# Normalisation on ScalarE, combination on VectorE alone, and router logits in four column parts

**Profiler page.** One profiled execution on the slowest core, in us unless ns is written; L12 is line 12 of the kernel. 1 busy time (PEld: TensorE's weight loads), 2 busy tenths in 40 slices (PEclk: granted clock), 3 DMA queues, 4 the chain that ended last, 5 costly groups with the idle time before them and its releaser, 6 DMA issues.

```text
span 1047.6 us, 13666 instructions
## 1 busy us (share of the span) xinstructions
PE 811.8 (77%) x3674; PEld 548.6 (52%) x3675; DVE 467.9 (45%) x1388; ACT 371.8 (35%) x1012; POOL 359.8 (34%) x378
## 2 busy tenths in 40 slices
PE   5998999629978989999085399916799977549980
PEld 2356777414553557777032178814577633338870
DVE  4723322175584532322556322245766665512224
ACT  3210333245523103333340055532555532015552
POOL 0372333340000742344406645552000001735554
PEclk9998999859989989999597699966899989669995
DMA  8942332330000232331921354360000000235438
GB/s 291 313 164 86 107 101 90 108 98 1 1 0 6 91 105 76 109 102 58 323 87 71 111 156 150 116 191 1 0 2 0 1 1 16 91 117 152 152 103 246
DMA packets 79776, 104.54 MB, mean 100 GB/s; under 512 B 10423, under 2 KB 68151, under 8 KB 79159
## 3 DMA queue, kind: packets, MB, share of 16 engines
q1 hardware_dynamic: 65318, 64.51, 20.1%
q0 software_dynamic: 14400, 39.34, 10.5%
HBM read 56.23 MB, written 47.58 MB: 99 GB/s over the span
## 4 chain that ended last, share of the span: by engine, by line
PE 67%; DVE 8%; POOL 7%; ACT 5%; DMA 5%; issue 5%; SPq 3%; DVEq 0%; ACTq 0%
PE bank L804 17%; PE bank L823 10%; PE bank L717 7%; POOL slot_rows L413 6%; PE bank L728 4%; PE bank L860 4%; PE bank L779 4%; PE bank L704 3%; PE bank L911 3%; PE bank L813 3%; DMA XT<-f_result_rows 3%; PE bank L685 2%; SPq L393 2%; PE bank L945 2%; PE bank L972 2%
## 5 line engine op out<-in xcount | busy, mean ns | idle before, releaser
L413 POOL DMA_INDIRECT f_result_rows<-arena x172 | 164.9, 959 | 249.7 <-ACT arena L524 239.8
L413 POOL DMA_INDIRECT slot_rows<-XN,slots x128 | 138.9, 1085 | 314.9 <-DVE slots L1146 277.1
L804 PE MATMUL bank<-w,arena 128*128 x688 | 206.9, 424 | 8.2 <-DVE arena L1235 5.9
L1243 DVE COPY arena<-bank 88x128 f32<-88x128 f32 (+1 forms) x250 | 65.2, 285 | 244.6 <-PE bank L813 244.6
L804 PEld LDWEIGHTS bank<-w,arena 128*128 128x128 f32 x688 | 131.4, 194 | 43.1 <-issue 13.1
L823 PE MATMUL bank<-w,arena 88*128 (+1 forms) x500 | 136.3, 380 | 0.0
L685 PE MATMUL bank<-ident,XN 128*128 128x128 f32 x192 | 41.8, 334 | 110.1 <-DVE XN L1064 95.8
L717 PE MATMUL bank<-XT,f_s 128*128 128x512 f32 (+1 forms) x256 | 115.9, 607 | 2.5 <-DVE arena L1194 2.5
L728 PE MATMUL bank<-f_s,arena 128*128 128x256 f32 (+1 forms) x256 | 72.7, 445 | 40.8 <-DVE X L1201 40.8
L511 ACT ACTIVATE arena<-bank 128x256 f32<-128x256 f32 x172 | 65.7, 383 | 97.3 <-PE bank L779 96.6
L685 PEld LDWEIGHTS bank<-ident,XN 128*128 128x128 f32 x192 | 24.1, 164 | 141.6 <-issue 121.8
(11 more groups left out here) (133 smaller groups left out, 1019.0 us busy)
## 6 DMA issues: line engine op xcount, KB each, us to landing
arena<-slot_rows SPq DMA_DIRECT2D x172, 128.0 KB, 2.2
XN<-f_result_rows SPq DMA_DIRECT2D x16, 512.0 KB, 6.2
XT<-f_result_rows SPq DMA_DIRECT2D x32, 256.0 KB, 6.3
slot_rows<-zeros SPq DMA_DIRECT2D x1, 6016.0 KB, 20.1
w<-in_f_w SPq DMA_DIRECT2D x1, 4096.0 KB, 14.7
w<-in_f_w SPq DMA_DIRECT2D x1, 2816.0 KB
f_result_rows<-arena POOLq DMA_INDIRECT x172, 2.6
X<-in_x SPq DMA_DIRECT2D x4, 512.0 KB, 4.6
```

The source lines that it names most:

```text
L413: pool.indirect_dma_start(out=dst, out_offset=bass.IndirectOffsetOnAxis(ap=idx, axis=0), in_=src, in_offset=None).then_inc(done.sem, 16)
L804: last = pe.matmul(bank[2 + q % 2][:, 0:2 * m.H], xsT[q % 2][:, k, :], L["w13"][:, k, bass.ds(e, 1), :], start=(k == 0), stop=(k == KD - 1))
L1243: last = dve.tensor_copy(hT[q % 2][0:kp, k, :], bank[4 + q % 2][0:kp, k * P:(k + 1) * P])
```

**Starting point.**

- time, median of 3 runs: 1048.23 us (1043.03 to 1048.94)
- profiled execution: own time: 1049.43 us
- its span: 1047.6 us
- TensorE matmul busy: 811.8 us (77%)
- VectorE busy: 467.9 us (45%)
- ScalarE busy: 371.8 us (35%)
- GpSimd busy: 359.8 us (34%)
- mean granted TensorE clock: 0.889
- share of the chain that ended last: TensorE 67%, VectorE 8%, GpSimd 7%, ScalarE 5%, DMA 5%

**Task.**

```python
# x: (4, 512, 256) float32 = 2048 tokens of 256 features
x = x + 0.5 * _L0_ffn_ref(_layernorm(x), ...)    # stage f0: 8 experts, hidden 176, shared hidden 352
x = x + _L0_attn_ref(_layernorm(x), ...)         # stage h: gated linear recurrence
x = x + 0.5 * _L0_ffn_ref(_layernorm(x), ...)    # f0
x = x + 0.5 * _L1_ffn_ref(_layernorm(x), ...)    # f1: 16 experts, hidden 128, shared hidden 128
x = x + _L1_attn_ref(_layernorm(x), ...)         # a: softmax attention, 4 heads
x = x + 0.5 * _L1_ffn_ref(_layernorm(x), ...)    # f1

def _layernorm(x, axis=-1, eps=1e-05):
    m = jnp.mean(x, axis=axis, keepdims=True)
    v = jnp.var(x, axis=axis, keepdims=True)
    return (x - m) / jnp.sqrt(v + eps)

# an ffn (f1; f0 is alike)
router_logits = x @ gate_w
scores = jax.nn.sigmoid(router_logits)
_, selected = jax.lax.top_k(scores + expert_bias[None, :], K)      # K = 2
...                                                                # weights of the two, normalised
shared = jax.nn.silu(x @ shared_gate_w) * (x @ shared_up_w) @ shared_down_w
for e in range(E):
    g, u = jnp.split(x @ experts_gate_up[e], 2, axis=-1)
    routed = routed + comb[:, e:e + 1] * (jax.nn.silu(g) * u @ experts_down[e])
return (shared + routed).reshape(b, s, h)
```

**Patch.** The normalisation moves from VectorE to ScalarE, as one activation per tile with scale 1/s and bias -m/s (the new `shift`). Both halves of the combination go to VectorE, in place of ScalarE's weighting and GpSimd's addition. The second result rows get a buffer of their own, Y2, and are loaded whole by ScalarE's queue while SyncE's queue loads the first rows. The statistics of the next group are now taken after the scales of the present one, the recurrence normalises groups 2 and 3 inside its loop, and TensorE transposes three of its four groups between the projections. Router weights are padded with zeros to 32 columns; the logits of a group's four tiles go to four 32-partition parts of one bank and come back with one transposition.

```diff
         XT = sb("XT", [P, KD, T])
         XN = sb("XN", [P, NTT, D])
+        Y2 = sb("Y2", [P, NTT, D])
         ident = sb("ident", [P, P])
...
             if n in LAYERS:
                 L = LAYERS[n]
-                order.append((n + "_router", [(L["router"], a[n + "_router"]), (L["bias"], a[n + "_bias"])]))
+                order.append((n + "_router", [(L["router"][:, :, 0:L["m"].E], a[n + "_router"]), (L["bias"], a[n + "_bias"])]))
                 order.append((n + "_shared", [(L["s1"], a[n + "_s1"]), (L["s3"], a[n + "_s3"]), (L["s2"], a[n + "_s2"])]))
...
             load_now(sp, "const")
             load_x(1)
+            sp.wait_ge(routers_set, len(LAYERS))
             load_now(sp, "f0_router")
...
                 sp.wait_ge(*s["up"](NG * len(LAYERS[s["kind"]]["m"].KS)))
                 first = y_rows[s["kind"]][0:T, :].rearrange("(g t p) d -> g p t d", g=NG, p=P)
-                second = y_rows[s["kind"]][T:2 * T, :].rearrange("(g t p) d -> g p t d", g=NG, p=P)
                 for g in range(NG):
                     sp.dma_start(XN[:, g * GT:(g + 1) * GT, :], first[g]).then_inc(s["y_in"][g].sem, 16)
-                    for k in range(KD):
-                        sp.dma_start(XT[:, k, g * GW:(g + 1) * GW].rearrange("p (t d) -> p t d", t=GT),
-                                     second[g][:, :, k * P:(k + 1) * P]).then_inc(s["y_in"][g].sem, 16)
                 if s["kind"] == "f0" and stages[n + 1]["kind"] == "f1":
...
         @block.gpsimd
         def _(pool):
+            for n in LAYERS:
+                pool.memset(LAYERS[n]["router"][:, :, :], 0.0).then_inc(routers_set, 1)
             pool.memset(epsc[:, :], EPS).then_inc(eps_set, 1)
...
                 tiles = LAYERS[s["kind"]]["m"].TILES
                 pool.wait_ge(*s["slotted"](1))
+                pool.wait_ge(*s["xn"](NTT))
                 for i in range(NTT):
...
                     pool.wait_ge(*s["r_y"](j + 1))
                     scatter(y_rows[s["kind"]], f_rows[:, j:j + 1], ys[j % R], s["y_out"][j % R])
-                pool.wait_ge(*s["shared_added"](NTT))
-                for i in range(NTT):
-                    if s["before_attention"] and i == 3 * GT:
-
-                        copy_sequence(stages[n + 1], 0)
-                        copy_sequence(stages[n + 1], 1)
-                    pool.wait_ge(*s["weighted1"](i + 1))
-                    pool.tensor_tensor(X[:, i, :], XN[:, i, :], X[:, i, :], ALU.add).then_inc(s["combined1"].sem, 1)
+                if s["before_attention"]:
+                    copy_sequence(stages[n + 1], 0)
+                    copy_sequence(stages[n + 1], 1)
         @block.scalar
         def _(act):
             act.wait_ge(eps_set, 1)
-
-            def weight(s, g):
-
-                if s is None or not s["mixes"]:
-                    return
-                act.wait_ge(*s["y_in"][g](16 * (1 + KD)))
-                for i in range(GT * g, GT * (g + 1)):
-                    act.activation(XN[:, i, :], XN[:, i, :], ACT.Copy,
-                                   scale=wts[:, 0, i:i + 1]).then_inc(s["weighted1"].sem, 1)
             def stdev(s, g):
                 act.wait_ge(*s["aggr"](g + 1))
                 act.activation(sd[:, bass.ds(g * GT, GT)], mv[:, bass.ds(g * GT, GT), 1], ACT.Sqrt,
                                bias=epsc[:, :]).then_inc(s["stdev"].sem, 1)
+
+            def normalise(s, g):
+                stdev(s, g)
+                act.wait_ge(*s["shift"](g + 1))
+                for i in range(GT * g, GT * (g + 1)):
+                    act.activation(XN[:, i, :], X[:, i, :], ACT.Identity, scale=rs[:, i:i + 1],
+                                   bias=shift[:, i:i + 1]).then_inc(s["xn"].sem, 1)
             def copy_xT(s, g, t, banks=2):
...
                 def logits(g):
                     act.wait_ge(*s["rl_psum"](g + 1))
-                    act.activation(lgT[0:m.E, :], bank[6][0:m.E, :], ACT.Copy).then_inc(s["rl_copied"].sem, 1)
+                    act.activation(lgT, bank[6][:, 0:P], ACT.Copy).then_inc(s["rl_copied"].sem, 1)
                 def shared_silu(first, end):
...
                         act.activation(f_sg[n % 2][0:kp, :], bank[2 + n % 2][0:kp, :], ACT.Silu).then_inc(s["silu"].sem, 1)
                 for g in range(NG):
-                    weight(s["prev"], g)
-                stdev(s, 0)
-                stdev(s, 1)
-                for g in range(NG):
+                    normalise(s, g)
                     for t in range(GT):
                         copy_xT(s, g, t)
-                    if g + 2 < NG:
-                        stdev(s, g + 2)
                     logits(g)
                 act.wait_ge(*s["lg_psum"](NG))
-                act.activation(f_score[:, 0:NTT * m.E], bank[7][:, 0:NTT * m.E], ACT.Sigmoid).then_inc(s["scored"].sem, 1)
+                act.activation(f_score[:, 0:NTT * m.E].rearrange("p (t e) -> p t e", e=m.E),
+                               bank[7][:, :].rearrange("p (t q) -> p t q", q=Q)[:, :, 0:m.E], ACT.Sigmoid).then_inc(s["scored"].sem, 1)
                 shared_silu(0, NG * nk)
...
                 xT(1, 1, 0)
                 rounds(act, m.TILES, step, more=2)
+
+                for q in range(R):
+                    act.wait_ge(*s["y_out"][q](16 * turns(m.TILES, q)))
+                second = y_rows[s["kind"]][T:2 * T, :].rearrange("(g t p) d -> g p t d", g=NG, p=P)
+                for g in range(NG):
+                    act.dma_start(Y2[:, g * GT:(g + 1) * GT, :], second[g]).then_inc(s["y_in"][g].sem, 16)
             def recurrence(s):
...
                         act.activation(g_keep[c], f, ACT.Sigmoid).then_inc(s["keep"].sem, 1)
                         act.activation(g_in[c], f, ACT.Sigmoid, scale=-1.0).then_inc(s["in_"].sem, 1)
-                        if g < 2:
-                            copy_xT(s, g + 2, 2 * c, banks=1)
+                        if g + 1 < NG:
+                            copy_xT(s, g + 1, 2 * c, banks=1)
                         act.wait_ge(*s["i_psum"](n + 1))
                         act.activation(g_si[c], i, ACT.Sigmoid).then_inc(s["si"].sem, 1)
-                        if g < 2:
-                            copy_xT(s, g + 2, 2 * c + 1, banks=1)
+                        if g + 1 < NG:
+                            copy_xT(s, g + 1, 2 * c + 1, banks=1)
                         act.wait_ge(*s["g_psum"](n + 1))
...
                         act.activation(g_so[c], g_o[c], ACT.Sigmoid).then_inc(s["so"].sem, 1)
                 loaded(act, "h")
-                for g in range(NG):
-                    weight(s["prev"], g)
-                for g in range(NG):
-                    stdev(s, g)
-                    if g < 2:
-                        for t in range(GT):
-                            copy_xT(s, g, t, banks=1)
+                normalise(s, 0)
+                for t in range(GT):
+                    copy_xT(s, 0, t, banks=1)
+                normalise(s, 1)
                 for g in range(NG):
                     first(g)
+                    if g + 2 < NG:
+                        normalise(s, g + 2)
                     if g == 2:
...
                         if known(b) and b < 2:
                             copy_xT(s, 2 + b, 2 * c + 1, banks=1)
-                for g in range(NG):
-                    weight(s["prev"], g)
-                stdev(s, 0)
-                stdev(s, 1)
+                normalise(s, 0)
                 copy_group(0)
                 queries(0, 0)
                 keys(0, 0)
-                stdev(s, 2)
+                normalise(s, 1)
                 copy_group(1)
-                stdev(s, 3)
+                normalise(s, 2)
+                normalise(s, 3)
                 sequences(act, step)
...
                 def logits_back(g):
                     pe.wait_ge(*s["rl_copied"](g + 1))
-                    for t in range(GT):
-                        i = GT * g + t
-                        last = pe.transpose(bank[7][:, i * E:(i + 1) * E], lgT[0:E, t * P:(t + 1) * P], ident[0:E, 0:E])
-                    last.then_inc(s["lg_psum"].sem, 1)
+                    pe.transpose(bank[7][:, g * P:(g + 1) * P], lgT, ident[:, :]).then_inc(s["lg_psum"].sem, 1)
                 def logits(g):
                     pe.wait_ge(*s["xT"](GT * (g + 1)))
                     for k in range(KD):
-                        last = pe.matmul(bank[6][0:E, :], L["router"][:, k, :], XT[:, k, g * GW:(g + 1) * GW],
-                                         start=(k == 0), stop=(k == KD - 1))
+                        for t in range(GT):
+                            last = pe.matmul(bank[6][t * Q:(t + 1) * Q, 0:P], L["router"][:, k, :],
+                                             XT[:, k, (GT * g + t) * P:(GT * g + t + 1) * P],
+                                             start=(k == 0), stop=(k == KD - 1))
                     last.then_inc(s["rl_psum"].sem, 1)
...
```

(92 more changed lines are left out.)

**After the run.** Run time went up by 1.4%.

The changed kernel takes 1059.89 us (median; 1058.13 to 1062.68) beside 1046.40 us for the kernel before (1038.29 to 1048.94). The ratio is 1.0138, with a 95% interval of 1.0112 to 1.0163: slower by 13.5 us. The profiled execution took 1061.23 us, a little above the median, and has a span of 1059.4 us, 11.8 us above the one before (1047.6).

The account below looks back on a forecast made before the run. The prediction took the kernel as six chained stages, changed at seams where TensorE waits for normalised rows. Fronts +19.5, recurrence -7, attention -7.5, f0-f1 seam 0 and last combination -2.5 made +2.5 on 1048.2: 1050 us, range 1034 to 1063.

Parts of the forecast that it names:

- strongest way to the other side: Router logits in four 32-column array parts, counted at 1.90 us: running together, 1.4 us less in 16 groups, about 1028 us.
- The fronts: Mixture fronts: ScalarE normalising makes a group about 6.4 us instead of 4.08; fronts one, three and six lose 6.5 each, +19.5.
- The first group: First group of a mixture front: loses about 1 us from the changed order.
- The shorter end behind the last logits: End of a mixture front: the narrower logits copy returns 0.8 us.
- The recurrence: Recurrence stage and seam before it: earlier projection start, less table loads and VectorE delay inside, -7 us.
- 11.6 us earlier start: Recurrence's first projection: starts near 222 instead of 233.61, since the first group no longer waits for the last group's weighting.
- some VectorE delay: Inside the recurrence: VectorE delay beside the table loads, of which together about 4.6 us should show.
- The four table loads: Inside the recurrence: square roots among the sigmoids cost four table loads of 1.28 us.
- The seam from f0 to f1: Between stages f0 and f1: earlier rows and slower groups cancel, 0.
- Attention: Attention, held by VectorE until the bias addition at 738.73: ends near 733 by the same steps, -7.5 us.
- The last combination: End of the kernel: the last combination no longer waits for GpSimd, -2.5 us.
- the case that had 0.31: Whole kernel: slower by over 1%, chance 0.31.

**Why the prediction was right, and where its sum was wrong.**

**The main cause.** The change is slower because, in the four mixture fronts (a front is the part of a stage from its first statistics to its first shared-expert matmul), ScalarE normalises between copying one group's logits and copying the next group's transposed tiles. From group to group that makes a chain of 6.17 us (logits 1.12, their copy 0.28, square root, reciprocal and shift, four normalising activations 2.08, last transpositions and copies) in which each step waits for the one ahead of it. With the four mixtures alone normalised on VectorE again, the changed kernel took 1032.3 us instead of 1059.9, 1.4% faster than the kernel before. Put alone into the kernel before, ScalarE's normalising took it from 1046.8 to 1103.2 us. The second cause is the new order inside the recurrence; with the old one put back the changed kernel took 1052.5 us.

**What hid most of it.** The router's logits in four 32-column parts, alone in the kernel before, gave 1028.9 us, a gain of 17.9. The prediction counted them at the old 1.90 us because it knew no row in which such parts run together. They took 1.08 us at the lower clock and 0.65 us at the higher. So that term was mis-sized by 0.8 us and more in each of 16 groups. The prediction named exactly this as its strongest way to the other side, 22 us off, with 1028 us. Its premise came true and its price was of the right size for the part alone; its total did not come true, because the other terms cost more than forecast.

The parts do not simply add. Alone they gave -17.9 and +56.4 us, 38.5 together, where the whole change gave +13.5; beside the quartered logits and the other changes the same normalising cost 27.6 us and not 56.4. What is left of the change beyond the two parts is small: the changed kernel normalising on VectorE, 1032.3 us, is 3.4 us above the quartered logits alone, which the spread of the four runs of each covers. The changed kernel with wide logits was not run, so how much the quartering saves inside it is not measured.

**The fronts.** Forecast were 6.4 us a group and +6.5 us for each of three fronts. Measured were 6.17 us a group and +3.0, +3.8 and +3.2. The first number came out near because errors cancelled: the logits were 0.8 us shorter, the four activations took 2.08 us instead of 1.70 (0.52 us each with scale and bias from memory, 0.425 with the scale alone), and the last transpositions and copies 1.9 instead of 1.65. That is luck. The prediction's own terms for a front also add up to about 7 us and not 6.5 (three times 2.3, plus 1, less 0.8). The front as a whole was overcounted, for the first step of the kernel before was not 4.08 us but 5.3 to 6.1. There the first logits took 3.1 to 3.6 us, at the lower clock for most of that time, so its four groups spread over 13.4 us in the second f0 front; the changed kernel's spread over 18.4. The shorter end behind the last logits gave back 1.2 us (0.8 forecast). The first group lost nothing (6.5 us behind the last result in both).

**The recurrence, the step that failed.** Forecast was -7: an 11.6 us earlier start, and 4.6 us lost inside. The start came 12.0 us earlier. Inside, the stretch grew from 70.2 to 92.8 us, so 22.6 were lost and the stage is 10.5 us longer. The prediction priced table loads and named "some VectorE delay". It did not follow the chain through the three engines: VectorE combines group 2 only after group 0's scans, ScalarE normalises after that, reloads a table and does four sigmoids before the copy that TensorE's second transposition waits for. Two such gaps held TensorE off the chain for about 15 us each. In them TensorE worked only half of the time, and its granted clock over the stretch fell from 0.97 to 0.88, which the prediction had no term for: TensorE was busy for 75.2 us instead of 67.1. With the old order and ScalarE still normalising, the stage took 101.7 us (111.9 with the change, 101.3 before) and the kernel 1052.5 us. With only VectorE's combination and statistics moved ahead of the gates, the stage shrank by 8.4 us in the trace and the kernel took 1055.7 us. The four table loads that the prediction did price, 5.1 us, went only together with the rest of the new order, so their share is not measured; two of them were hidden behind VectorE.

**The seam from f0 to f1.** Forecast 0, measured +1.7. The second result rows were still coming in on ScalarE's queue while SyncE's queue had gone on to 6 MB of expert weights. The third group's landed some 27 us behind the loop's end, the last group's before had landed after 16.8, and VectorE stood 4.5 us. With the weights held back until all rows had landed the seam was 3.1 us shorter in the trace. The gain in the median, 1.1 us, is not clear of the runs' spread. The Trainium skill, DMA: Bandwidth & Descriptors, section Queues, rings and completion order, says that each DMA engine takes turns between the queues for which it has work. That agrees with this wait of 4.5 us and with its absence once the weights were no longer queued beside the rows.

**What held.** Attention was forecast at -7.5 us and came out at -7.2, for the reason given: VectorE's bias addition ended 41.9 us behind the loop's last rows instead of 49.5. The last combination, forecast at -2.5, came out at -2.5.

**The sum.** The forecast was +2.5 us; the change gave +13.5, inside the range given (1034 to 1063) and nearly 10 us above its likeliest value of 1050. The largest chance, 0.41, was on a change within 1%; 1.4% slower is the case that had 0.31. The recurrence alone was missed by 17.5 us; the fronts, forecast at 19.5, came to 11.7 with the seam from f0 to f1, and gave 7.8 of it back. The direction was right, but it came of a small sum of large terms, and the two largest had errors of opposite sign. That the total fell inside the range owes as much to luck as to the parts.

**What to carry to other kernels.**

Moving work from a busier to an idler engine pays only if the work leaves the chain: an operation put between two links of a loop that three engines share costs at least its full length every round (four activations of 2.08 us took the pitch from 3.83 to 6.17 us here), and the waiting can lower TensorE's clock on top. Before moving it, write down for one round what each engine does in program order and which copy or product the next engine waits for. When a change bundles several parts, measure them singly: here one part alone was worth -17.9 us, and the bundle was +13.5. Do not add the single results up either: -17.9 and +56.4 make 38.5.

**What the runs showed of the hardware.**

- Four matmuls of 32 output columns that go to four partition ranges of one bank run largely side by side: 16 matmuls of 128 columns took 0.64 to 0.65 us at a granted clock of 1.00 and 1.08 us at 0.50, where four of 512 columns took 1.90 and 3.55. At the start of a run the recorded clock is no guide: it reads 1.00 in the changed kernel's first front, where the sixteen took 1.08 us as they do elsewhere at 0.50.
- ScalarE's normalising cost 56.4 us beside wide logits and 27.6 us beside quartered ones and the rest of the change. Part of the difference is the clock, which was low in both (0.67 and 0.53 in the second f0 front): the lower level adds up to 1.65 us to a group's wide logits but only 0.43 us to its quartered ones. Over 16 groups that is up to 20 us, an estimate from these rows.
- VectorE's two-operand update of X took 1.6 to 1.7 us for four tiles once GpSimd no longer added beside it. In the kernel before, four took 2.97 and 2.72 us (at 210.48 and 215.09) while GpSimd was adding, and 1.67 us (at 224.52) when it had finished. The second of these is not only a wait for GpSimd's sums: the sums it needs were ready at 216.26, and it ended at 217.81, while GpSimd had begun on the next group. What slows it is not shown.
